# Second convolution's statistics: the low image of pair 13 measured by bn_stats on VectorE, not by a squared sum on ScalarE

## The chip, the cores and the metric

The kernel runs on one Trainium2 chip as one program on its eight cores. Every core computes both convolutions and their batch statistics for all 32 images (the statistics need the whole batch, and nothing is exchanged between cores), with its own four images placed first. Only for those four does it go on to the attention and the expert layers. The metric is device time of the slowest core in microseconds (us); the number for a kernel is the median of several executions.

## The reference, cut to what matters

```
out = conv3x3(binarize(x), binarize(w1))            # x: 32 x 128 x 28 x 28
out = clip(batchnorm_train(out, gamma1, beta1), -1, 1)
out = conv3x3(binarize(out), binarize(w2)) + x      # the residual
out = clip(batchnorm_train(out, gamma2, beta2), -1, 1)
  # batchnorm_train: mean and variance of a channel over 32 images x 784 pixels
t = tokens of out;  t = t + attention(layernorm(t));  t = t + experts(layernorm(t))
```

The change concerns the mean and variance of the second `batchnorm_train`. All 32 images, after the residual is added, enter into them, for each of the 128 channels (one channel on each partition).

## The kernel before, in words

**Pairs of images.** Two images are packed into one fp16 input of the convolution, a "high" one (odd, 2g+1) scaled by 2047 and a "low" one (even, 2g). There are sixteen pairs g = 0 to 15 (LAST = 15). TensorE runs 18 matmuls for a pair (L1319), into one of four PSUM slots (psA, psW, psF, psX in turn). ScalarE rounds the product to get the high image (`round_high`, L732) and writes it in fp16 (`keep_high`, L738). TensorE subtracts it in PSUM (`subtract_high`, L1328), and what is left is the low image.

**Residual and statistics of the second convolution.** VectorE adds the input to the high image (`high_residual`, L1063) and to the low image (`low_residual`, L1071), both in place in `xres`. The same instruction can also give the sum over the image (`accum_out`), which appears in the profile as a second short instruction, DVE_READ_ACCUMULATOR. ScalarE makes the sum of squares of the image (`residual_squares`, which calls L742: an ACTIVATE with Square, followed by an ACTIVATION_READ_ACCUMULATOR). An image measured in this way gives one triple (784, mean, 784 times variance) in `moments`. The other way is `half_moments` (L977): VectorE's bn_stats over half an image, 392 elements, which gives six numbers for a half; ScalarE has no part in it. Before the change the low images of pairs 0 and 15 are measured in this second way (four halves, `halves2 = 4`) and the other 30 images in the first (`summed2 = 30`). Pair 0's two bn_stats stand in VectorE's program at the end of the loop's round g = 8.

**Order around the end of the second convolution.** Each engine works through its own instructions in program order. VectorE's round g of the loop holds the low residual of pair g-1 and the high residual of pair g, and, up to g = 13, the packing of pair g+2. After the loop come the low residual of pair 15 in two halves, a bn_stats, `means` (L1007), a bn_stats, `centres` (L1013), and `spreads` (L1020), which waits until ScalarE has made all squared sums. Then come bn_aggr over all entries (L1025), an addition (L1026), the power -1/2 on GpSimd (L663), and the affine constants (L1028, L1029, L1101), which the batch norm of the core's own four images takes (L825 on ScalarE, L1130 on VectorE), followed by clips (L1135). With the first clip TensorE's window transposes begin (L1373).

ScalarE's round g holds the rounding of pair g, the squares of high image g-1, the fp16 copy of pair g, and the squares of low image g-2. After the last pair's roundings and copies it makes four squared sums in this order:

```
residual_squares(LAST - 1, 1)
residual_squares(LAST - 2, 0)
residual_squares(LAST - 1, 0)
residual_squares(LAST, 1)
```

Behind them in its program stand two scalings of expert weights (L822, L816) and then its part of the batch norm.

TensorE bridges the wait for the statistics with spare matmuls whose results nobody reads (`warm_up`, L1292): 22 behind the last subtraction and 9 after the variance is ready.

**Afterwards** all engines follow one written order of steps. For each of eight half images (chains) the weights of the experts are written to a buffer in HBM and read back broadcast over the partitions (`token_weights`, L585 and L591, on SP's queue); `weigh` (L1268) waits for that.

Of the kernel before, what the change touches and what calls it, by code (L numbers as in the profile page):

```python
# [34 lines left out]
IMAGES, SIDE = 32, 28  # L35
# [5 lines left out]
PAIRS = IMAGES // 2  # L41
LAST = PAIRS - 1
# [5 lines left out]
LOW_SUMMED = range(1, LAST - 2, 2)  # L48
# [165 lines left out]
def build(nc, x, w1, w2, gamma1, beta1, gamma2, beta2, Wt, Wx, bh, Wa, ba, router_w,  # L214
# [4 lines left out]
    with ExitStack() as ctx:  # L219
        def sb(name, shape, dt=F32):  # L220
            return ctx.enter_context(nc.sbuf_tensor(name, shape, dt))
# [4 lines left out]
        def sem(name):  # L226
            return ctx.enter_context(nc.semaphore(name))

        def shared(arena, at, shape, dt=F32):

            n = 1
            for s in shape[1:]:
                n *= s
            words = n if dt == F32 else (n + 1) // 2
            v = arena[0:shape[0], at:at + words]
            if dt != F32:
                v = v.bitcast(dt)[:, 0:n]
            if len(shape) == 3:
                v = v.rearrange("p (a b) -> p a b", b=shape[2])
            if len(shape) == 4:  # L240
                v = v.rearrange("p (a b c) -> p a b c", b=shape[2], c=shape[3])
            return v, at + words
# [31 lines left out]
        bnp = sb("bnp", [P, 4])  # L274
        bna = sb("bna", [P, 2, 2])
        bnv = sb("bnv", [P, 2, 5])
        halves1, halves2 = 2 * (PAIRS - len(LOW_SUMMED)), 4
        summed1, summed2 = PAIRS + len(LOW_SUMMED), IMAGES - 2
        stats = sb("stats", [P, halves1 * 6 + IMAGES * 3])
        moments = stats[:, halves1 * 6:].rearrange("p (m s) -> p m s", s=3)  # L280
        sums = sb("sums", [P, 2, IMAGES])
# [7 lines left out]
        xres, at = shared(arena, 0, [P, IMAGES, T])  # L289
        conv1, at = shared(arena, at, [P, IMAGES, T], F16)  # L290
        pads, at = shared(arena, at, [P, PAD_RING, PAD * PAD], F16)
        bits, at = shared(arena, at, [P, 2, 2 * T], F16)
        rounded, at = shared(arena, at, [P, 2, T])
        squares, at = shared(arena, at, [P, T], BF16)
        cw_bin, at = shared(arena, at, [P, P * TAPS], BF16)
        cw, at = shared(arena, at, [P, 2, TAPS * P], F16)
# [11 lines left out]
        at = QUAD * T  # L308
        tokens, at = shared(arena, at, [P, QUAD, T + 2 * EDGE])
        windows, at = shared(arena, at, [P, QUAD, NT * P])  # L310
        streams, at = shared(arena, at, [P, QUAD, T])
        h, at = shared(arena, at, [P, RING, RB * QW])
        q4, at = shared(arena, at, [P, QW])
        k4, at = shared(arena, at, [P, KW])
        sc, at = shared(arena, at, [P, HALF + 2 * EDGE])
        prob, at = shared(arena, at, [TILE, BATCHES, QUAD * HT * BAND])
        pmax, at = shared(arena, at, [TILE, QUAD * HT])
        psumr, at = shared(arena, at, [TILE, QUAD * HT])
        pinv, at = shared(arena, at, [TILE, QUAD * HT])
        wide, at = shared(arena, at, [TILE, 2, HT * WIN])  # L320
        wideT, at = shared(arena, at, [WIN, HT, TILE])
        sq, lsum, lvar = [], [], []
        for b in range(QUAD):
            for kept, shape in ((sq, [P, HT, P]), (lsum, [P, HT]), (lvar, [P, HT])):
                v, at = shared(arena, at, shape)
                kept.append(v)
        rstd, at = shared(arena, at, [P, BATCHES * QUAD, HT])
        rBs, at = shared(arena, at, [P, SPAN])
        sq2, at = shared(arena, at, [TOK, LT, P])
        lsum2, at = shared(arena, at, [TOK, LT])  # L330
        x2, at = shared(arena, at, [TOK, LT, P])
        lvar2, at = shared(arena, at, [TOK, 2, LT])
        rstd2, at = shared(arena, at, [TOK, 2, LT])
        x2T, at = shared(arena, at, [P, 2, HALF])
        xhl, at = shared(arena, at, [P, 2, 2 * HALF], F16)
        cT, at = shared(arena, at, [EXPERTS, 2, HALF])
        cTh, at = shared(arena, at, [STACK, 2, HALF], F16)
        tw, at = shared(arena, at, [TOK, LT, STACK])
        tw_high, at = shared(arena, at, [TOK, LT * EXPERTS], F16)
        top, at = shared(arena, at, [TOK, LT, EXPERTS])  # L340
        place, at = shared(arena, at, [TOK, LT, EXPERTS])
        place = place.bitcast(U32)
        chosen, at = shared(arena, at, [TOK, LT, 2, EXPERTS])
        tilt, at = shared(arena, at, [TOK, LT, 2, EXPERTS])
        gap, at = shared(arena, at, [TOK, LT, 2])
        gate, at = shared(arena, at, [TOK, LT, 2])
        spread, at = shared(arena, at, [P, SPREAD_RING, HALF * EXPERTS])
        hidden, at = shared(arena, at, [P, HIDDEN_RING, HALF])
        weighed, at = shared(arena, at, [P, WEIGHED_RING, HALF])
        halves, at = shared(arena, at, [P, SPLIT_RING, 2 * HALF], F16)  # L350
        t1h, at = shared(arena, at, [P, HALF], F16)
        t1l, at = shared(arena, at, [P, HALF], F16)
# [33 lines left out]
        s_resid = [sem("low_residual_added"), sem("high_residual_added")]  # L386
# [72 lines left out]
        def halves_of(v):  # L459
            return v.rearrange("p (b n) -> p b n", b=2)  # L460
# [4 lines left out]

        def sums_2(g, high):

            return g if high else LAST + g

        def split_at(v):  # L470

# [248 lines left out]
        def _(act):  # L720
# [20 lines left out]
            def square_sum(v, n):  # L741
                return a_.activation(squares, v, ACT.Square, accum_out=sums[:, 1, n:n + 1])  # L742
# [44 lines left out]
            def residual_squares(g, high):  # L787
                act.wait_ge(s_resid[high], 2 * g + 2)
                if squared[0]:
                    act.wait_ge(s_sums[1], squared[0])  # L790
                squared[0] += 1
                square_sum(xres[:, 2 * g + high, :], sums_2(g, high)).then_inc(s_sums[1], 1)
# [12 lines left out]
                round_high(1, LAST, side, side + 1)  # L805
                keep_high(1, LAST, side, side + 1)
            residual_squares(LAST - 1, 1)
            residual_squares(LAST - 2, 0)
            residual_squares(LAST - 1, 0)
            residual_squares(LAST, 1)  # L810

# [112 lines left out]
        def _(dve):  # L924
# [47 lines left out]
            def half_moments(ready, count, image, h):  # L972

                dve.wait_ge(ready, count)
                at = entry[0]
                entry[0] += 1
                return v_.bn_stats(stats[:, at * 6:at * 6 + 6], image[:, h * HALF:(h + 1) * HALF])  # L977
# [70 lines left out]
            def bits_of_conv1(g):  # L1048

                v_.tensor_scalar(bits[:, g % 2, :], conv1[:, 2 * g:2 * g + 2, :].rearrange("p a n -> p (a n)"),  # L1050
                                 bnv[:, 0, 2:3], bnv[:, 0, 3:4], ALU.mult, ALU.is_ge).then_inc(s_bits, 1)

            def place_high(g):

                dve.wait_ge(s_bits, PAIRS + 2 * g + 1)
                v_.tensor_scalar(bits[:, g % 2, T:], bits[:, g % 2, T:], HIGH, CENTRE, ALU.mult,
                                 ALU.subtract).then_inc(s_bits, 1)

            def high_residual(g):

                dve.wait_ge(s_rounded, 2 * (PAIRS + g) + 2)
                n, at = 2 * g + 1, sums_2(g, 1)
                v_.scalar_tensor_tensor(xres[:, n, :], rounded[:, g % 2, :], ROUND_EVEN, xres[:, n, :], ALU.subtract,  # L1063
                                        ALU.add, accum_out=sums[:, 0, at:at + 1]).then_inc(s_resid[1], 2)

            def low_residual(g, h0=0, h1=2):

                dve.wait_ge(s_lowps, 2 * g + h1)
                at = sums_2(g, 0)
                r = halves_of(xres[:, 2 * g, :])[:, h0:h1]  # L1070
                v_.scalar_tensor_tensor(r, conv_ps[g % SLOTS_A][:, h0:h1, 0:HALF], 1.0, r, ALU.mult, ALU.add,  # L1071
                                        accum_out=sums[:, 0, at:at + 1] if 0 < g < LAST else None).then_inc(s_resid[0], h1 - h0)

            for g in range(2):
                bits_of_conv1(g)
# [2 lines left out]
            for g in range(PAIRS):  # L1078
                if g + 2 < PAIRS:
                    bits_of_conv1(g + 2)  # L1080
                if g > 0:
                    low_residual(g - 1)
                if g + 2 < PAIRS:
                    place_high(g + 2)
                high_residual(g)
                if g + 2 < PAIRS:
                    pack(1, g + 2)
                if g == PAIRS // 2:
                    entry[0] = halves1 - halves2
                    for side in range(2):  # L1090
                        half_moments(s_resid[0], 2, xres[:, 0, :], side)
            for side in range(2):
                low_residual(LAST, side, side + 1)
            half_moments(s_resid[0], 2 * LAST + 1, xres[:, 2 * LAST, :], 0)
# [463 lines left out]
```

## Time and profile before

| | us |
|---|---|
| median of 3 runs (lowest to highest) | 290.41 (289.76 to 290.54) |
| the profiled execution's own time | 290.32 |
| its span on the slowest core, number 6 | 288.6 |
| spans of the eight cores | 286.0 to 288.6 |
| busy on core 6: TensorE / VectorE / ScalarE / GpSimd | 261.4 / 242.6 / 212.1 / 57.4 |

The profile shows one execution. The span runs from a core's first to its last instruction; the execution's own time is 1.72 us longer. In a timeline row the columns are start, duration, engine, line of the kernel, operation, output <- input, shapes, count and, in brackets, the idle time ahead of it with what ended it. Durations of neighbouring instructions of one engine can overlap a little, since the next one starts while the last results are still being written.

### The profile page before, as it was taken

Reading aid. Unit: us, or ns where it says so; the run is one execution under the profiler, and the core shown is the slowest. Engines: PE = TensorE matmul, PEld = TensorE weight load, DVE = VectorE, ACT = ScalarE, POOL = GpSimd, SP = SyncE. Lnnn points to the kernel's source line nnn. Section 1 sums busy time; section 2 is a strip of 40 time slices with the busy share of each in tenths; the row PEclk is TensorE's granted clock in tenths of the full one; section 3 lists DMA queues with packets and bytes.
Section 4 is the critical chain, followed back from the end, with each engine's and each line's share of the span. In section 5 each row is a group of like instructions: output and inputs, shape, how many; then the busy total and the mean of one; then the engine's idle time right before and its main releaser. Section 6 shows DMA issues by size and latency. Waiting matters only on the chain.

```text
span 288.6 us, 5082 instructions; the slowest of 8 cores (286.0 to 288.6 us)
## 1 busy us (share of the span) xinstructions
PE 261.4 (91%) x1671; PEld 152.6 (53%) x1671; DVE 242.6 (84%) x597; ACT 212.1 (73%) x396; POOL 57.4 (20%) x72
## 2 busy tenths in 40 slices
PE   6499999998999999987887687889999999999995
PEld 2255555564555555544652243465665657666552
DVE  1448999997799999966899899788879889897884
ACT  1139999895279999998689589779775757856852
POOL 8200000003200000001756368131052110103000
PEclk9999999999999999999999979999999999999999
DMA  6999999100000000000000000071616344541670
GB/s 160 294 330 324 324 318 319 33 0 2 0 0 5 0 0 2 0 0 5 0 3 0 0 2 0 2 217 20 215 16 239 94 160 150 185 172 26 231 279 28
DMA packets 11786, 30.00 MB, mean 104 GB/s; under 512 B 2184, under 2 KB 5360, under 8 KB 11760
## 3 DMA queue, kind: packets, MB, share of 16 engines
q1 hardware_dynamic: 11760, 29.69, 31.8%
q8 instruction: 13, 0.21, 0.3%
q14 instruction: 13, 0.11, 0.1%
HBM read 27.98 MB, written 1.71 MB: 103 GB/s over the span
## 4 chain that ended last, share of the span: by engine, by line
PE 59%; DVE 12%; ACT 11%; DMA 8%; issue 6%; POOL 3%; DVEq 0%; SPq 0%; ACTq 0%; POOLq 0%
PE psA L1319 10%; PE psX L1527 8%; PE psF L1319 6%; PE psW L1319 6%; PE psX L1319 6%; DMA arena<-token_weights 4%; ACT arena L845 3%; DMA arena<-in_x_dram 3%; ACT arena L742 2%; PE psA L1453 2%; PE psA L1502 1%; PE psF L1418 1%; DVE arena L525 1%; PE psX L1502 1%; PE psX L1504 1%
## 5 line engine op out<-in xcount | busy, mean ns | idle before, releaser
L742 ACT ACTIVATE arena<-arena 128x784 bf16<-128x784 f32 (+1 forms) x52 | 44.0, 847 | 0.4
L1527 PE MATMUL psX<-arena,w2f 128*128 128x392 f32 x92 | 37.4, 504 | 0.2 <-DVE arena L1268 0.2
L1268 DVE TENSOR_TENSOR arena<-arena 128x392 f32<-128x392 f32 x64 | 34.4, 566 | 2.5 <-issue 0.8
L1319 PE MATMUL psA<-arena 128*128 128x392 f16 x144 | 28.4, 355 | 5.6 <-DVE arena L959 5.6
L738 ACT ACTIVATE arena<-arena 128x784 f16<-128x784 f32 (+1 forms) x34 | 27.5, 810 | 0.4
L845 ACT ACTIVATE arena<-arena,bh 128x1568 f32<-128x1568 f32 x16 | 24.6, 1594 | 1.7 <-DVE arena L525 1.7
L1319 PE MATMUL psX<-arena 128*128 128x392 f16 x144 | 25.8, 332 | 0.1
L1319 PE MATMUL psW<-arena 128*128 128x392 f16 x144 | 25.8, 332 | 0.0
L1319 PE MATMUL psF<-arena 128*128 128x392 f16 x144 | 25.8, 332 | 0.0
L663 POOL TENSOR_TENSOR bnv<-bnv,neg_half 128x1 f32<-128x1 f32 x2 | 1.2, 576 | 118.7 <-DVE bnv L1026 118.7
L1319 PEld LDWEIGHTS psA<-arena 128*128 128x128 f16 x144 | 14.6, 103 | 18.2 <-issue 8.9
L917 ACT ACTIVATE arena<-psA,rwT 128x392 f32<-128x392 f32 x32 | 18.7, 583 | 3.2 <-DVE arena L1268 1.6
L917 ACT ACTIVATE arena<-psX,rwT 128x392 f32<-128x392 f32 x32 | 18.6, 582 | 2.5 <-PE psX L1504 2.5
L713 POOL TENSOR_TENSOR arena<-arena,neg_half 98x4 f32<-98x4 f32 x8 | 9.3, 1159 | 54.3 <-DVE arena L1207 54.2
L1319 PEld LDWEIGHTS psX<-arena 128*128 128x128 f16 x144 | 13.9, 97 | 10.8 <-DVE arena L959 0.5
L1319 PEld LDWEIGHTS psW<-arena 128*128 128x128 f16 x144 | 14.0, 97 | 10.5 <-issue 0.2
L1319 PEld LDWEIGHTS psF<-arena 128*128 128x128 f16 x144 | 14.0, 97 | 10.4
L732 ACT ACTIVATE arena<-psA 128x784 f32<-128x784 f32 x8 | 6.6, 826 | 17.5 <-PE psA L1319 17.0
L1527 PEld LDWEIGHTS psX<-arena,w2f 128*128 128x128 f32 x92 | 15.8, 190 | 6.2 <-issue 1.2
L959 DVE TENSOR_TENSOR arena<-arena 128x784 f16<-128x784 f16 x32 | 18.3, 572 | 0.6
L1063 DVE SCALAR_TENSOR_TENSOR arena<-arena 128x784 f32<-128x784 f32 x16 | 15.5, 969 | 1.0 <-ACT arena L732 1.0
L1418 PE MATMUL psF<-arena,wa 128*32 128x392 f32 x128 | 13.8, 509 | 2.6 <-ACT arena L845 2.6
(220 smaller groups left out, 603.9 us busy)
## 6 DMA issues: line engine op xcount, KB each, us to landing
arena<-in_x_dram SPq DMA_DIRECT2D x16, 784.0 KB, 18.9
arena<-token_weights SPq DMA_DIRECT2D x16, 784.0 KB, 7.4
out_dram<-arena SPq DMA_DIRECT2D x8, 196.0 KB, 8.1
arena<-in_L_conv_w_dram SPq DMA_DIRECT2D x2, 576.0 KB, 13.1
w1f<-in_L_ffn_w_dram SPq DMA_DIRECT2D x1, 512.0 KB, 17.2
w2f<-in_L_ffn_w_dram SPq DMA_DIRECT2D x1, 512.0 KB, 17.5
token_weights<-arena SPq DMA_DIRECT2D x8, 12.2 KB
bh<-in_L_attn_bh_dram SPq DMA_DIRECT2D x4, 0.1 KB
```

The lines of the kernel that those rows point to most:

```text
L713: g_.tensor_tensor(rstd2[:, n % 2, :], lvar2[:, n % 2, :], neg_half[0:TOK, 0:LT], ALU.pow).then_inc(s_rstd2, 1)
L732: a_.activation(halves_of(rounded[:, g % 2, :])[:, h0:h1], conv_ps[g % SLOTS_A][:, h0:h1, 0:HALF], ACT.Copy, scale=1.0 / HIGH, bias=ROUND_ ...
L738: a_.activation(halves_of(conv1[:, 2 * g + 1, :])[:, h0:h1], halves_of(rounded[:, g % 2, :])[:, h0:h1], ACT.Copy, bias=-ROUND_EVEN, accum_ ...
L742: return a_.activation(squares, v, ACT.Square, accum_out=sums[:, 1, n:n + 1])
L845: a_.activation(v, v, ACT.Tanh, bias=bh4[:, 0:1]).then_inc(s_tanh, 1)
L917: a_.activation(hidden[:, v % HIDDEN_RING, :], up[v % 2][:, 0:HALF], ACT.Gelu, bias=rwT[:, 1, j:j + 1], scale=1.0 / W_SCALE).then_inc(s_ge ...
L959: v_.tensor_tensor(img(pads[:, n % PAD_RING, :])[:, 1:1 + SIDE, 1:1 + SIDE], rows_of(bits[:, g % 2, 0:T]), rows_of(bits[:, g % 2, T:]), AL ...
L1063: v_.scalar_tensor_tensor(xres[:, n, :], rounded[:, g % 2, :], ROUND_EVEN, xres[:, n, :], ALU.subtract, ALU.add, accum_out=sums[:, 0, at:a ...
L1268: v_.tensor_tensor(weighed[:, v % WEIGHED_RING, :], hidden[:, v % HIDDEN_RING, :], spread[:, b % SPREAD_RING, j * HALF:(j + 1) * HALF], AL ...
L1319: ins = mm(dst[:, b, 0:HALF], cw[:, c, k * P:(k + 1) * P], pad[:, b * ROWS + k // 3:b * ROWS + k // 3 + ROWS, k % 3:k % 3 + SIDE], start=( ...
L1418: ins = mm(psF[COLS * c:COLS * (c + 1), 0, 0:HALF], w_, h[:, (BLOCKS * b + j) % RING, at_:at_ + HALF], start=(j == 0), stop=(j == BLOCKS - 1))
L1527: mm(acc[:, 0:HALF], w2f[:, j, :], weighed[:, v % WEIGHED_RING, :], start=False, stop=(j == EXPERTS - 1)).then_inc(s_down, 1)
```

## The change

VectorE makes two bn_stats on the low image of pair 13 (LAST - 2), at the end of the loop's round g = 14. Its sum is no longer collected in `low_residual`, and `residual_squares(LAST - 2, 0)` is gone from ScalarE's tail. The counts follow: six halves and 29 summed images. `sums_2` closes the gap in the numbering, and the six half entries still end at `halves1`, so nothing else moves in memory.

```diff
-        halves1, halves2 = 2 * (PAIRS - len(LOW_SUMMED)), 4
-        summed1, summed2 = PAIRS + len(LOW_SUMMED), IMAGES - 2
+        halves1, halves2 = 2 * (PAIRS - len(LOW_SUMMED)), 6
+        summed1, summed2 = PAIRS + len(LOW_SUMMED), IMAGES - 3
...
-            return g if high else LAST + g
+            return g if high else LAST + g - (g == LAST - 1)
...
             residual_squares(LAST - 1, 1)
-            residual_squares(LAST - 2, 0)
             residual_squares(LAST - 1, 0)
             residual_squares(LAST, 1)
...
-                                        accum_out=sums[:, 0, at:at + 1] if 0 < g < LAST else None).then_inc(s_resid[0], h1 - h0)
+                                        accum_out=sums[:, 0, at:at + 1] if g not in (0, LAST - 2, LAST) else None).then_inc(s_resid[0], h1 - h0)
...
                     for side in range(2):
                         half_moments(s_resid[0], 2, xres[:, 0, :], side)
+                if g == LAST - 1:
+                    for side in range(2):
+                        half_moments(s_resid[0], 2 * LAST - 2, xres[:, 2 * (LAST - 2), :], side)
```

## Rows read from the trace of the kernel before

**Rows 1.** Busy window, core 6: length, PE, PEld, DVE, ACT, POOL busy (count), clock, DMA.
```profile
122.00:132.00 10.00, 8.75 (x52) 4.84 (x51) 6.73 (x17) 9.52 (x20) 0.00 (x0) 1.00 0.00 0
```

**Rows 2.** Chain of waits, core 6, end of second convolution: start, length, what.
```profile
131.39 0.96 ACT arena L742 x2
...
132.38 0.21 DVE stats L1020
...
132.61 0.68 DVE bna L1025
...
133.55 0.59 POOL bnv L663
```

**Rows 3.** Timeline of ScalarE, core 6: the tail.
```profile
129.31 0.86 ACT L742 ACTIVATE arena<-arena 128x784 bf16<-128x784 f32 x1
...
130.35 0.86 ACT L742 ACTIVATE arena<-arena 128x784 bf16<-128x784 f32 x1
...
131.39 0.86 ACT L742 ACTIVATE arena<-arena 128x784 bf16<-128x784 f32 x1
...
134.80 2.53 ACT L825 ACTIVATE arena<-arena,bnv 128x416 f32<-128x416 f32 x4 [0.56 <-DVE bnv L1101]
```

**Rows 4.** Timeline of VectorE, core 6: rounds 14 and 15 and the tail.
```profile
123.56 0.97 DVE L1071 SCALAR_TENSOR_TENSOR arena<-psW,arena 128x784 f32<-128x784 f32 x1 [0.75 <-PE psW L1328]
124.46 0.08 DVE L1071 DVE_READ_ACCUMULATOR arena<-psW,arena 128x1 f32 x1
124.46 0.97 DVE L1063 SCALAR_TENSOR_TENSOR arena<-arena 128x784 f32<-128x784 f32 x1
...
126.95 0.97 DVE L1071 SCALAR_TENSOR_TENSOR arena<-psF,arena 128x784 f32<-128x784 f32 x1 [1.51 <-PE psF L1328]
...
127.92 0.97 DVE L1063 SCALAR_TENSOR_TENSOR arena<-arena 128x784 f32<-128x784 f32 x1
...
130.80 0.19 DVE L1013 TENSOR_TENSOR stats<-stats,sums 128x30 f32<-128x30 f32 x1
132.38 0.20 DVE L1020 TENSOR_TENSOR stats<-sums,stats 128x30 f32<-128x30 f32 x1 [1.39 <-ACT arena L742]
```

**Rows 5.** The same timeline at pair 0's two bn_stats.
```profile
105.51 1.03 DVE L977 BATCH_NORM_STATS2 stats<-arena 128x6 f32<-128x392 f32 x2
```

**Rows 6.** Groups by line and form, VectorE: both bn_aggr; count, busy us, mean ns, idle.
```profile
L1025 DVE BATCH_NORM_AGGREGATE bna<-stats 128x2 f32<-128x186 f32 x1 | 1.0, 994 | 0.0
L1025 DVE BATCH_NORM_AGGREGATE bna<-stats 128x2 f32<-128x114 f32 x1 | 0.7, 669 | 0.0
```

**Rows 7.** Timeline of TensorE, core 6: around the statistics.
```profile
128.61 3.81 PE L1292 MATMUL psW<-arena,ident 128*128 128x392 f16 x22
133.53 1.67 PE L1292 MATMUL psW<-arena,ident 128*128 128x392 f16 x9 [1.10 <-DVE bnv L1026]
135.63 2.05 PE L1373 MATMUL psA<-centre,arena 128*128 128x128 f32 x16 [0.44 <-DVE arena L1135]
```

**Rows 8.** Half-microsecond busy windows where the clock falls: core 6, then core 1.
```profile
167.50:168.00 0.50, 0.50 (x4) 0.26 (x3) 0.50 (x1) 0.36 (x1) 0.50 (x1) 0.62 0.00 0
...
165.00:165.50 0.50, 0.50 (x5) 0.36 (x4) 0.50 (x1) 0.39 (x2) 0.50 (x1) 0.58 0.00 0
```

**Rows 9.** Timeline of TensorE around it: core 6, then core 1.
```profile
166.68 0.60 PE L1440 MATMUL psW<-ident,arena 112*128 112x112 f32 x4 [2.46 <-POOL arena L704]
...
171.62 1.13 PE L1453 MATMUL psA<-arena 128*128 128x104 f32 x8
...
164.73 0.72 PE L1440 MATMUL psW<-ident,arena 112*128 112x112 f32 x4 [2.47 <-POOL arena L704]
...
169.73 1.13 PE L1453 MATMUL psA<-arena 128*128 128x104 f32 x8
```

**Rows 10.** Tile token_weights, core 6; then its second read on the chain of waits.
```profile
DMA to landing us min/median/max: 5.4/7.4/8.9
...
225.80 6.30 DMA arena<-token_weights
```

## The prediction

> **What bounds the kernel now.** I read the spans of the cores first, then the busy windows over the last stage of the second convolution, then the chain of waits through it, and last the timelines of the three engines there.
>
> In the window from 122 to 132 us ScalarE is busy for 9.52 of 10 us, TensorE for 8.75 and VectorE for 6.73 [rows 1]. So the end of this stage is ScalarE's. The chain of waits says the same, link by link [rows 2]: ScalarE's last squared sum (131.39, 0.96 us with its accumulator read) releases `spreads` on VectorE at 132.38, then come bn_aggr (0.68), and the power on GpSimd (133.55). The reader should see in VectorE's timeline that `spreads` had been waiting: `centres` ends at 130.80 + 0.19 = 130.99, and the row of `spreads` has 1.39 us of idle time in front of it, ended by ScalarE [rows 4]. What follows (power, constants, batch norm, clip, first transpose) is a chain of single steps that no other engine can shorten, and the first transpose at 135.63 waits for a clip [rows 7]. Up to there, a microsecond taken from ScalarE's tail is a microsecond of the kernel, until VectorE's own tail becomes the later one.
>
> **ScalarE loses one pass.** The four last squared sums start about 1.04 us apart: 129.31, 130.35, 131.39 [rows 3]. The one at 129.31 is the low image of pair 13, the one taken out. The two behind it move up by 1.04 us if their inputs are there. Low image 14 would be squared from 129.31; its residual on VectorE runs from 126.95 for 0.97 us, to 127.92. High image 15 would be squared from 130.35; its residual runs from 127.92 for 0.97 us, to 128.89 [rows 4]. Both are over a microsecond early, so no new wait arises. The last sum starts at 130.35 in place of 131.39, and `spreads` can start at 132.38 - 1.04 = 131.34. That is -1.04.
>
> **VectorE gains two operations and loses a short one.** The pair of bn_stats stands behind the high residual of pair 14, which starts at 124.46 and takes 0.97 us. The next instruction is the low residual of pair 14, which starts at 126.95 after 1.51 us of idle time, because it waits for TensorE's subtraction [rows 4]. Two bn_stats over 392 fp32 elements took 1.03 us as a pair at pair 0 [rows 5]. Their own wait, for the low residual of pair 13 (from 123.56, 0.97 us), is over before they are reached. They run from about 125.44 to 126.47, or from 125.52 to 126.55 if the accumulator read ahead of them takes its full 0.08 us. So 0.4 to 0.5 us of the idle stretch is left, and they cost nothing. What hides them is TensorE's work on pair 15, which goes on meanwhile. If that cover were gone, they would cost VectorE up to 1.03 us: its tail would end at 132.02 in place of 130.99, which is later than the new 131.34. The accumulator read of pair 13 that goes (0.08 us, at 124.46 [rows 4]) gains nothing, as it too lies ahead of a wait.
>
> Behind the two new operations on VectorE are queued the low residual of pair 14, the high one of pair 15, and the two halves of low image 15 with their bn_stats. ScalarE's squares of pair 14 and 15 wait for the first two of these; with 0.4 us to spare none is touched.
>
> A rule speaks against this edit. The Trainium skill, in "VectorE: DVE Perf Modes", section "Rules for kernel authors", advises to lower the number of VectorE operations, since each pays its own drain whatever is done about semaphores; here that number rises by one. By the rule, counted at full price, the pair would cost 1.03 - 0.08 = 0.95 us and nearly cancel the gain; by the rows it costs nothing, since the 1.51 us stand idle.
>
> **The aggregation grows.** bn_aggr reads 4 x 6 + 30 x 3 = 114 numbers before, and 6 x 6 + 29 x 3 = 123 after. It took 669 ns for 114 and 994 ns for the first convolution's 186 [rows 6], which is 4.5 ns a number, so nine more cost 0.04 us. The bounds are 0 and 0.33 us (the whole step to 186); I take 0.04, as the size is close to the lower row. `means`, `centres` and `spreads` work on 29 columns in place of 30, which I count as nothing.
>
> **What moves along.** ScalarE reaches its two weight scalings 1.04 us earlier and then waits for the batch norm's constants, as it does now with 0.56 us of idle time [rows 3]; since the constants come 1.00 us earlier, that wait stays at about 0.6 us. TensorE's 22 spare matmuls end at 128.61 + 3.81 = 132.42. The variance that lets the other nine start comes at 133.53 - 1.00 = 132.53, so its gap of 1.10 us shrinks to 0.1. The nine take 1.67 us and end at 134.20, ahead of the first transpose at 135.63 - 1.00 = 134.63 [rows 7]. So TensorE doesn't become late, but this margin is nearly used up: a further gain of that size would wait for the 22 spare matmuls.
>
> **The sum.** -1.04 + 0.04 = -1.00 us on every step from the aggregation on. All cores run the same program, so the slowest one (core 6) moves like the others. From the execution's own 290.32 us this gives 289.32. The median of the runs stands 0.09 us above that execution, and with it I get 289.41, rounded to 289.4. If the growth of bn_aggr takes its upper bound, the sum is -0.71; with growth of nothing it is -1.04.
>
> **The clock later on.** There is one place behind the tail at which TensorE's granted clock falls to its lower level (1.2 GHz): after the wait of 2.46 us ahead of L1440. On core 6 it falls some 1.0 us behind the start of L1440, in the window from 167.5 to 168 (mean 0.62), and on core 1 some 0.4 us behind it, in the window from 165 to 165.5 (mean 0.58) [rows 8, 9]. The time from L1440 to L1453 is 171.62 - 166.68 = 4.94 us on core 6 and 169.73 - 164.73 = 5.00 us on core 1 [rows 9]. So where in that stretch the fall lands is worth 0.06 us, either way, and I add it to the range only. The Trainium skill, in "TensorE: Matmul & The Clock Gate", section "What's actually happening", says that the gate's observation runs freely and does not restart with a kernel; by it, a shift of 1 us can place the fall elsewhere in the work, as the two cores show, and the sum would be -0.94 to -1.06.
>
> **The rivals.**
>
> *The pair of bn_stats isn't hidden, and VectorE's tail becomes the bound.* It would need them to be served behind the idle stretch, or to take much longer than at pair 0. VectorE's tail then ends at 130.99 + 1.03 = 132.02 and `spreads` starts at about 132.05 in place of 132.38: a gain of 0.33 - 0.04 = 0.29 us, 290.1. For it: VectorE's slack at the end is only 0.35 us (131.34 - 130.99). Against it: the idle stretch has half a microsecond more than they need, and their input is long finished.
>
> *The gain is given back later.* Behind the attention the kernel waits for the token weights that go through HBM. One such read is on the chain with 6.30 us; from issue to landing the reads take between 5.4 and 8.9 us, with a median of 7.4 [rows 10]. If reads on the chain land 1.0 us later relative to the work than now, the time is as before, 290.4. For it: on such reads the other cores' traffic bears. Against it: all cores shift by the same 1.00 us, so their traffic keeps its order.
>
> *Slower.* The same place, but beyond its break-even. From 1.0 us of extra landing time on the chain the change makes the kernel slower. If that read goes from the median to the longest landing seen, it costs 8.9 - 7.4 = 1.5 us, which gives -1.0 + 1.5 = +0.5, 290.9. Against it speaks the same as above, and that the longest is one of sixteen on this core.
>
> *The change doesn't do what it says.* ScalarE might then make as many squared sums as before; but the call is gone, and `spreads` waits for 29 in place of 30, so I give it nothing.
>
> **How the numbers follow.** Forecast (-1.00 us, 289.4): 0.75, with a range of its own from 289.0 to 289.8 (the bounds above, and the spread of the median, as the three runs lie between 289.76 and 290.54). VectorE as the bound (290.1): 0.08. Given back (290.4): 0.10. Slower (290.9): 0.07. A measurement of this kernel can tell a change from none at about 0.3%, here 0.87 us. The forecast lies only 0.13 us beyond that, so about a quarter of it falls within: faster 0.56, same 0.19 + 0.08 + 0.10 = 0.37, slower 0.07. For 8 in 10 the range goes from 288.8, a little below the forecast's own, to 290.3, which takes in the first rival.
>
> **What would show each step right or wrong.** ScalarE's tail has three squared sums in place of four behind its last copies, 1.04 us apart, with no wait among them. The two bn_stats lie between the high residual of pair 14 and the low one, whose idle time falls from 1.51 to about 0.5 us. The idle time ahead of `spreads` falls from 1.39 to about 0.35 us and is still ended by ScalarE; were it gone, or ended by VectorE, the first rival is at work. bn_aggr takes about 0.71 us. TensorE's gap ahead of the nine spare matmuls falls to about 0.1 us. The first transpose starts 1.00 us earlier relative to the end of the last convolution matmul, and the time from it to the end of the span stays as it was on each core; if it is longer by 1 us, the second rival has taken the gain. The prediction is wrong if the median stays above 290.1 or falls below 288.8.

## The result and the profile after

The changed kernel takes 289.32 us (median of 15 runs) beside 290.57 us for the kernel before (15 runs on the same chip). The ratio, worked out from the runs in the faster of the chip's two states and not from the two medians, is 0.995, with a 95% interval from 0.9931 to 0.9968. Timed once more, later, it is 289.34 beside 290.62 us, 0.9964 (0.9945 to 0.9984). The forecast was 289.4 us, a ratio of 0.9966, which lies in both intervals, in the first one near its end. The medians lie 1.25 us apart, a little more than the 1.00 us of the sum; where the rest may come from is told below.

The chain of waits through the end of the second convolution, slowest core (core 0 in this execution), start, length, what:

```profile
130.00 0.96 ACT arena L742 x2
...
130.98 0.21 DVE stats L1019
...
131.22 0.72 DVE bna L1024
...
132.20 0.59 POOL bnv L663
...
134.28 2.05 PE psA L1375 x16
```

It is the chain of [rows 2] link by link: ScalarE's last squared sum still releases VectorE. ScalarE's timeline shows the three sums that are left, 1.02 and 1.04 us apart, beside 1.04 us in [rows 3], and its wait for the constants:

```profile
127.94 0.84 ACT L742 ACTIVATE arena<-arena 128x784 bf16<-128x784 f32 x1
...
128.96 0.86 ACT L742 ACTIVATE arena<-arena 128x784 bf16<-128x784 f32 x1
...
130.00 0.86 ACT L742 ACTIVATE arena<-arena 128x784 bf16<-128x784 f32 x1
...
133.45 2.53 ACT L824 ACTIVATE arena<-arena,bnv 128x416 f32<-128x416 f32 x4 [0.61 <-DVE bnv L1103]
```

VectorE's timeline, to be read against [rows 4] and [rows 5]; in brackets the idle time ahead of a row:

```profile
123.21 0.97 DVE L1070 SCALAR_TENSOR_TENSOR arena<-psW,arena 128x784 f32<-128x784 f32 x1 [0.75 <-PE psW L1330]
124.10 0.97 DVE L1062 SCALAR_TENSOR_TENSOR arena<-arena 128x784 f32<-128x784 f32 x1
124.99 0.09 DVE L1062 DVE_READ_ACCUMULATOR arena<-arena 128x1 f32 x1
124.99 1.03 DVE L976 BATCH_NORM_STATS2 stats<-arena 128x6 f32<-128x392 f32 x2
126.60 0.97 DVE L1070 SCALAR_TENSOR_TENSOR arena<-psF,arena 128x784 f32<-128x784 f32 x1 [0.57 <-PE psF L1330]
...
130.45 0.18 DVE L1012 TENSOR_TENSOR stats<-stats,sums 128x29 f32<-128x29 f32 x1
130.98 0.20 DVE L1019 TENSOR_TENSOR stats<-sums,stats 128x29 f32<-128x29 f32 x1 [0.35 <-ACT arena L742]
131.22 0.71 DVE L1024 BATCH_NORM_AGGREGATE bna<-stats 128x2 f32<-128x123 f32 x1
```

The two bn_stats take 1.03 us of what had been 1.51 us of idle time, 0.57 us are left, and the low residual of pair 14 is released by TensorE as before. The idle time ahead of `spreads` has fallen from 1.39 to 0.35 us and is still ended by ScalarE.

Because the cores start their convolutions at different times, I read all stages as distances on one core. The first column runs from the start of the last matmul of the last subtraction (L1330 in the changed kernel) to the end of ScalarE's last sum. "bn_aggr to bn_aggr" is the time from the start of the first convolution's to the start of the second's; the next column runs on to the first window transposes. Medians over the eight cores, which agree within 0.03 us (all in us):

| kernel | last subtraction to end of ScalarE's sums | bn_aggr to bn_aggr | bn_aggr to transposes |
|---|---|---|---|
| before | 3.91 | 64.60 | 3.02 |
| changed | 2.87 | 63.56 | 3.06 |
| moments alone | 3.91 | 64.60 | 3.02 |
| square removed alone | 2.87 | 63.56 | 3.01 |
| pair uncovered | 2.87 | 64.25 | 3.06 |
| one more image | 2.87 | 63.23 | 3.10 |
| balanced tail | 2.87 | 63.38 | 3.11 |
| four more spare | 2.87 | 63.57 | 3.06 |
| changed again | 2.87 | 63.56 | 3.06 |
| one more, delayed | 2.87 | 64.43 | 3.10 |
| before, delayed | 3.91 | 65.45 | 3.02 |

So the change is -1.04 in the second column and +0.04 in the third, -1.00 us, on every core. The two profiled executions differ by more, 288.6 to 286.7 us on their slowest cores: the slowest core's first bn_aggr starts at 68.01 before and 67.66 after (-0.35, ahead of all that was changed), then come the -1.04 and +0.04, and from the transposes to the end it is 152.98 and 152.38 (-0.60). A single execution's span is a poor judge of 1 us here.

### The profile page after: what moved, and what is told of

The parts are those of the page before. It is cut to its first block, busy times and chain, and to the rows that moved or that the text cites. A ratio compares the mean times of both kernels' runs of the same rounds, so it can differ in the third digit from the quotient of the medians.

```text
span 286.7 us, 5080 instructions; the slowest of 8 cores (283.8 to 286.7 us)
## 1 busy us (share of the span) xinstructions
PE 260.0 (91%) x1671; PEld 152.2 (53%) x1671; DVE 243.8 (85%) x598; ACT 211.0 (74%) x394; POOL 57.9 (20%) x72
## 4 chain that ended last, share of the span: by engine, by line
PE 62%; DVE 12%; ACT 11%; issue 6%; POOL 5%; DMA 3%; DVEq 0%; ACTq 0%; POOLq 0%
PE psA L1321 10%; PE psX L1529 9%; PE psF L1321 6%; PE psW L1321 6%; PE psX L1321 6%; ACT arena L844 4%; PE psA L1455 2%; DVE arena L525 2%; DMA arena<-token_weights 2%; PE psA L1504 2%; ACT arena L742 2%; PE psA L1506 2%; PE psA L1505 2%; PE psX L1504 2%; PE psX L1506 2%
## 5 line engine op out<-in xcount | busy, mean ns | idle before, releaser
L742 ACT ACTIVATE arena<-arena 128x784 bf16<-128x784 f32 (+1 forms) x51 | 43.2, 847 | 0.3
```

## The experiments

**The two bn_stats alone.** The kernel before with the pair added on VectorE, its results left in a spare tile; the squares stay.

```diff
+        spare = sb("spare", [P, 12])
...
+                if g == LAST - 1:
+                    for side in range(2):
+                        dve.wait_ge(s_resid[0], 2 * LAST - 2)
+                        v_.bn_stats(spare[:, side * 6:side * 6 + 6], xres[:, 2 * (LAST - 2), side * HALF:(side + 1) * HALF])
```

> The kernel before, with the two bn_stats on low image 13 added on VectorE behind round 14 and their result written to a spare tile that nobody reads; ScalarE still makes all four squared sums. My theory (the pair lies in VectorE's idle stretch): the idle time ahead of the low residual of pair 14 falls from 1.51 to about 0.5 us, that residual starts no later, the idle time ahead of the wait for the squared sums stays at 1.39 us, the time from the first convolution's bn_aggr to the second's stays at 64.60 us, and the whole stays within 0.3 us of the kernel before. Rival (each further VectorE operation is paid for): VectorE's tail ends up to 1.03 us later, so the idle time ahead of the wait falls to about 0.4 us, with the whole unchanged still, because that wait covers it.

Measured: 290.82 us, ratio 1.0016 (0.9978 to 1.0054). VectorE's timeline on the slowest core:

```profile
123.67 1.03 DVE L1096 BATCH_NORM_STATS2 spare<-arena 128x6 f32<-128x392 f32 x2
125.26 0.97 DVE L1072 SCALAR_TENSOR_TENSOR arena<-psF,arena 128x784 f32<-128x784 f32 x1 [0.56 <-PE psF L1333]
...
130.68 0.20 DVE L1021 TENSOR_TENSOR stats<-sums,stats 128x30 f32<-128x30 f32 x1 [1.39 <-ACT arena L743]
```

The pair eats idle time in front of the low residual and nothing behind it: the 1.39 us ahead of `spreads` are untouched. The rival is out.

**The squared sum removed alone.** The changed kernel without the pair: against the kernel before, the sums of low image 13 are gone on both engines and nothing takes their place, so the statistics leave this image out. Cut to what matters, against the kernel before:

```diff
-        summed1, summed2 = PAIRS + len(LOW_SUMMED), IMAGES - 2
+        summed1, summed2 = PAIRS + len(LOW_SUMMED), IMAGES - 3
...
-            residual_squares(LAST - 2, 0)
```

> The kernel before without the squared sum of low image 13 and without anything in its place, so the statistics of the second batch norm leave this image out. My theory (all of the gain is ScalarE's removed pass, and the pair of bn_stats costs nothing): the same as the changed kernel, that is 63.56 us from bn_aggr to bn_aggr, but for a bn_aggr of 111 numbers, about 0.05 us shorter than that over 123; the whole some 1.05 us below the kernel before. Rival (the pair costs part of the gain in the changed kernel): this one gains more than the changed kernel, up to 1.39 us, that is 63.2 us from bn_aggr to bn_aggr.

Measured: 289.15 us, ratio 0.9943 (0.9914 to 0.9972), and 63.56 us from bn_aggr to bn_aggr, the same as the changed kernel. With the pair absent the idle time ahead of the low residual is back at 1.52 us, while that ahead of `spreads` is 0.35 us, as in the changed kernel:

```profile
127.49 0.97 DVE L1070 SCALAR_TENSOR_TENSOR arena<-psF,arena 128x784 f32<-128x784 f32 x1 [1.52 <-PE psF L1327]
...
131.88 0.20 DVE L1019 TENSOR_TENSOR stats<-sums,stats 128x29 f32<-128x29 f32 x1 [0.35 <-ACT arena L742]
132.11 0.66 DVE L1024 BATCH_NORM_AGGREGATE bna<-stats 128x2 f32<-128x111 f32 x1
```

The pair costs the changed kernel nothing but the longer bn_aggr (0.66 here for 111 numbers, 0.71 there for 123).

**The pair without its cover.** The changed kernel, with the pair behind the low residual of pair 15.

```diff
-                if g == LAST - 1:
-                    for side in range(2):
-                        half_moments(s_resid[0], 2 * LAST - 2, xres[:, 2 * (LAST - 2), :], side)
             for side in range(2):
                 low_residual(LAST, side, side + 1)
+            for side in range(2):
+                half_moments(s_resid[0], 2 * LAST - 2, xres[:, 2 * (LAST - 2), :], side)
```

> The changed kernel with the two bn_stats moved from the end of round 14 to behind the low residual of pair 15, where VectorE has no idle stretch. My theory (the place is what makes them free): VectorE's tail ends 1.03 us later and becomes the bound, the wait for the squared sums has no idle time in front of it any more, and the time from bn_aggr to bn_aggr is 64.60 - 0.33 = 64.27 us in place of 63.56; of the gain of 1.00 us some 0.29 are left. Rival (VectorE's place does not matter, only ScalarE's count of passes): 63.56 us as in the changed kernel, 1.00 us gained.

Measured: 290.14 us, ratio 0.999 (0.9955 to 1.0025), and 64.25 us from bn_aggr to bn_aggr. VectorE's timeline has no bracket ahead of `spreads`: nothing is waited for there any more, VectorE itself is the bound.

```profile
129.12 1.49 DVE L976 BATCH_NORM_STATS2 stats<-arena 128x6 f32<-128x392 f32 x3
...
131.08 0.18 DVE L1012 TENSOR_TENSOR stats<-stats,sums 128x29 f32<-128x29 f32 x1
131.36 0.20 DVE L1019 TENSOR_TENSOR stats<-sums,stats 128x29 f32<-128x29 f32 x1
```

Of the 1.04 us that ScalarE gives, 0.69 are lost (64.25 - 63.56). The same two operations, some 4 us later in VectorE's program, cost most of the gain.

**One more image.** Pair 12's low image too goes to VectorE, at the end of round 13.

```diff
-        halves1, halves2 = 2 * (PAIRS - len(LOW_SUMMED)), 6
-        summed1, summed2 = PAIRS + len(LOW_SUMMED), IMAGES - 3
+        halves1, halves2 = 2 * (PAIRS - len(LOW_SUMMED)), 8
+        summed1, summed2 = PAIRS + len(LOW_SUMMED), IMAGES - 4
...
-                if g > 2:
+                if 2 < g < LAST - 1:
                     residual_squares(g - 2, 0)
...
-                if g == LAST - 1:
+                if g in (LAST - 2, LAST - 1):
                     for side in range(2):
-                        half_moments(s_resid[0], 2 * LAST - 2, xres[:, 2 * (LAST - 2), :], side)
+                        half_moments(s_resid[0], 2 * g, xres[:, 2 * (g - 1), :], side)
```

> The changed kernel with one more low image, that of pair 12, measured by two bn_stats on VectorE (at the end of round 13) in place of ScalarE's squared sum. My theory (after the change VectorE's tail is only 0.35 us behind ScalarE's): ScalarE's last sum ends up to 1.04 us earlier again, but the wait for the sums now ends on VectorE itself, with no idle time in front of it, and the time from bn_aggr to bn_aggr falls by only 0.35 us to 63.21 us; bn_aggr grows by another 0.04 us, so the whole is 0.31 us below the changed kernel, 1.31 us below the kernel before. The two bn_stats of pair 12 find only 0.75 us of idle time and push the low residual of pair 13 back by about 0.3 us, which the idle time behind it takes up. Rival 1 (ScalarE still sets the end): another full 1.04 us, 62.52 us. Rival 2 (VectorE is full and the push reaches its tail): no gain or a loss against the changed kernel, 63.56 us or more.

Measured: 289.0 us, ratio 0.9957 (0.993 to 0.9983), 63.23 us from bn_aggr to bn_aggr and 3.10 on to the transposes. VectorE's timeline:

```profile
121.84 1.03 DVE L976 BATCH_NORM_STATS2 stats<-arena 128x6 f32<-128x392 f32 x2
122.78 0.95 DVE L1070 SCALAR_TENSOR_TENSOR arena<-psW,arena 128x784 f32<-128x784 f32 x1
...
126.08 0.97 DVE L1070 SCALAR_TENSOR_TENSOR arena<-psF,arena 128x784 f32<-128x784 f32 x1 [0.50 <-PE psF L1330]
...
130.14 0.20 DVE L1019 TENSOR_TENSOR stats<-sums,stats 128x28 f32<-128x28 f32 x1
```

The end of ScalarE's timeline:

```profile
128.71 0.86 ACT L742 ACTIVATE arena<-arena 128x784 bf16<-128x784 f32 x1
129.47 0.19 ACT L742 ACTIVATION_READ_ACCUMULATOR arena<-arena 128x1 f32 x1
```

ScalarE is done at 129.66, 0.48 us before `spreads` starts. My theory held: the second image gives 0.33 us (63.56 to 63.23), not another 1.04. Less 0.04 for bn_aggr it is 0.29 us better than the changed kernel in the trace; by the times the two can't be told apart (their intervals overlap).

**A balanced tail.** On top of that, the order around pair 15 is changed on three engines.

```diff
             for g in range(LAST):
                 conv(1, g)
                 if g > 0:
                     subtract_high(g - 1)
+            conv(1, LAST, (0,))
+            subtract_high(LAST - 1)
+            conv(1, LAST, (1,))
...
+                if g == LAST - 1:
+                    keep_high(1, g)
                 if g > 0:
                     residual_squares(g - 1, 1)
-                keep_high(1, g)
+                if g < LAST - 1:
+                    keep_high(1, g)
...
+                if g == LAST:
+                    for side in range(2):
+                        half_moments(s_resid[0], 2 * LAST - 2, xres[:, 2 * (LAST - 2), :], side)
                 high_residual(g)
```

> The kernel with one more image (pair 12 also on VectorE), and the order around pair 15 changed so that VectorE's tail starts earlier: TensorE subtracts high image 14 between the two halves of pair 15's convolution, ScalarE writes the fp16 copy of high image 14 ahead of the squares of high image 13, and VectorE does the low residual of pair 14 ahead of pair 13's two bn_stats. My theory (the end of the stage is the later of ScalarE's and VectorE's tails, now 0.48 us apart): VectorE's tail ends some 0.5 us earlier, ScalarE's some 0.2 us later, as the second half of pair 15's convolution is 0.33 us later; ScalarE's last sum sets the end again, and the time from bn_aggr to bn_aggr is about 63.0 us, 0.25 us below the kernel with one more image and 1.6 us below the kernel before. Rival (TensorE's order is what holds VectorE and the split costs it a stall): TensorE waits between the two halves, all of pair 15 comes later, and the time is 63.2 us or more.

Measured: 289.29 us, ratio 0.9958 (0.9942 to 0.9975), and 63.38 us, 0.15 worse than with one more image alone. The rival was right. TensorE's timeline:

```profile
123.71 1.69 PE L1327 MATMUL psX<-arena 128*128 128x392 f16 x9
125.49 0.51 PE L1336 MATMUL psF<-arena,minus_high 128*128 128x392 f16 x2
125.83 1.69 PE L1327 MATMUL psX<-arena 128*128 128x392 f16 x9
```

A row of ScalarE's timeline:

```profile
127.56 0.50 ACT L732 ACTIVATE arena<-psX 128x392 f32<-128x392 f32 x1 [0.34 <-PE psX L1327]
```

And one of VectorE's:

```profile
131.58 0.20 DVE L1022 TENSOR_TENSOR stats<-sums,stats 128x28 f32<-128x28 f32 x1 [0.36 <-ACT arena L742]
```

The two halves of pair 15's convolution start 2.12 us apart, where each takes some 1.5, so the second half comes 0.6 us later and not 0.33: TensorE waited a moment for the copy. ScalarE then stands idle for 0.34 us in front of the second half's rounding, and it sets the end again (0.36 us ahead of `spreads`).

**Four more spare matmuls.** The changed kernel with 26 in place of 22 ahead of the variance.

```diff
-WARM_UP = (12, 22, 20, 12)
+WARM_UP = (12, 26, 20, 12)
```

> The changed kernel with 26 in place of 22 spare matmuls ahead of the variance. My theory (TensorE has 0.1 us left ahead of the nine spare matmuls and 0.44 us ahead of the first transpose): four more at 0.17 us add 0.69 us, 0.2 us more than both gaps hold, so that the first transposes start 0.2 us later, 3.06 + 0.2 = 3.3 us after bn_aggr. Rival (the spare matmuls lie in a wait whatever their number): 3.06 us, as in the changed kernel.

Measured in a single execution: 289.45 us, and the transposes start 3.06 us after bn_aggr, not 3.3. TensorE's timeline of the changed kernel:

```profile
128.26 5.58 PE L1294 MATMUL psW<-arena,ident 128*128 128x392 f16 x31
134.28 2.05 PE L1375 MATMUL psA<-centre,arena 128*128 128x128 f32 x16 [0.44 <-DVE arena L1137]
```

And of this one:

```profile
129.06 5.97 PE L1294 MATMUL psW<-arena,ident 128*128 128x392 f16 x35
135.08 2.05 PE L1375 MATMUL psA<-centre,arena 128*128 128x128 f32 x16
```

Here 35 spare matmuls run without a stop in 5.97 us and end 0.05 us ahead of the transposes. They just fit: one takes 0.165 us in a row of them ((3.81 - 1.67) / 13 by [rows 7]), so 31 alone would take 5.97 - 0.66 = 5.31 us, and 0.27 us of TensorE's time were free within the 5.58 us, where I had worked out 0.1.

**The changed kernel again**, unedited, on the chip of the last two.

> The changed kernel once more, beside the balanced one on the same chip. My theory (the whole gain is the 1.00 us of the tail): 63.56 us from bn_aggr to bn_aggr, 3.06 us from there to the first transposes, and a time 1.0 us below the kernel before, with an interval that holds 0.9966. Rival (something later gains as well): a time 1.4 us or more below it, with an interval that lies below 0.9966.

Measured: 289.34 us, ratio 0.9964 (0.9945 to 0.9984), 63.56 and 3.06 us in the stages. The interval holds 0.9966, as my theory wants.

**Two delayed kernels**, for the clock (below). The kernel with one more image with three bn_stats behind `centres` that nobody reads, and the kernel before with five:

```diff
             centres(summed2)
+            for i in range(3):
+                v_.bn_stats(spare[:, 6 * i:6 * i + 6], xres[:, 2 * LAST, 0:HALF])
```

> The kernel with one more image, with three bn_stats whose results nobody reads put on VectorE ahead of the wait for the squared sums, so that all that follows the statistics moves back by 1.43 us, to where it stands in the kernel before (63.23 + 1.43 = 64.66 us from bn_aggr to bn_aggr). The question is the fall of TensorE's clock behind the wait ahead of L1440 (4.8 to 5.0 us from there to L1453 with a fall, 4.4 without). So far it came on 15 of 16 core records with an unchanged tail, on 17 of 32 with a tail 1.0 us shorter, and on 1 of 16 with one 1.2 or 1.3 us shorter. Theory A (the distance from the convolutions to that wait decides): falls on at least 6 of 8 cores again. Theory B (the fall is chance, or goes with the other order of work around pair 12 to 15, not with the distance): at most 3 of 8, as in the kernel with one more image.

> The kernel before with five bn_stats whose results nobody reads put on VectorE ahead of the wait for the squared sums. VectorE's tail ends 2.38 us later, of which its idle time of 1.39 us takes up all but 0.99 us, so the time from bn_aggr to bn_aggr is 65.6 us. Theory A (the distance from the convolutions to the wait ahead of L1440 decides whether the clock falls there): another distance, another share than 15 of 16 may come; I expect falls on at least 6 of 8, since the share rose with the distance so far. Theory B (chance): the share of all records so far, some 4 of 8.

Measured in a single execution each: 289.54 and 291.19 us; the delays are 1.20 and 0.85 us, less than the 1.43 and 0.99 I had set, as the first of the operations starts in the wait behind `centres`. The clock falls on 8 of 8 cores in the first, which decides for theory A against the 1 of 8 of the same order of work undelayed; and on 5 of 8 in the second, which misses theory A's count of at least 6 and lies near theory B's 4, so it decides nothing.

## Why the prediction was right, and where it was not

*ScalarE loses one pass* (-1.04): 3.91 - 2.87 = 1.04 us from the last subtraction to its last sum, and no new wait among the three that are left.

*The pair is hidden*: shown three ways, by the pair alone, the square alone, and the pair uncovered. The idle time left is 0.57 us, not 0.4 to 0.5, since the next instruction starts 0.08 us before the row ahead of it ends, which I had counted in full. The rule that I weighed against the trace (the Trainium skill, "VectorE: DVE Perf Modes", section "Rules for kernel authors": fewer VectorE operations) is borne out where VectorE has no idle time, with 0.69 us lost, and is without effect where it has 1.51.

*bn_aggr grows by 0.04*: 0.67 to 0.71 us, and 3.02 to 3.06 us to the transposes.

*The sum*, -1.00: 64.60 + 3.02 = 67.62 before, 63.56 + 3.06 = 66.62 after. That the time itself is met within 0.1 us is luck in part: the forecast counted from 290.41 us, and the kernel before took 290.57 us beside the changed one.

*The time behind the first transpose* did not stay as it was on each core, as the forecast had asked for: between the two profiled executions it changed by -1.11 to +0.35 us, core by core. The clock, below, and the pairs of cores, in the last section, have a part in that.

*TensorE's margin ahead of the nine spare matmuls* was missed. The gap itself came out as forecast: between the end of the 22nd matmul's row and the start of the next one's it is 0.10 us. But I took it for all that was left, and rows of matmuls overlap: in a row of them the next one starts some 0.17 us before the row ahead of it ends, so 0.27 us were free. So the sentence that a further gain of that size would wait for the spare matmuls fell too. With one more image the row of 22 starts 0.77 us earlier relative to the first bn_aggr, as ScalarE comes to pair 15 sooner, and the gap even grew, to 0.60 us.

*The clock later on* was missed as well. I priced it at 0.06 us, by two cores that both had the fall in the stretch from L1440 to L1453. I had not asked whether it could stay out. TensorE's timeline of that stretch, changed kernel, core 0 (L1442 and L1455 are the lines then named L1440 and L1453):

```profile
165.34 0.60 PE L1442 MATMUL psW<-ident,arena 112*128 112x112 f32 x4 [2.47 <-POOL arena L704]
165.78 2.15 PE L1294 MATMUL psA<-w1hl,ident 128*128 128x392 f16 x12
168.95 0.87 PE L1420 MATMUL psF<-arena,wa 128*32 128x392 f32 x8 [1.01 <-ACT arena L844]
169.74 1.13 PE L1455 MATMUL psA<-arena 128*128 128x104 f32 x8
```

The same on core 2:

```profile
164.33 0.60 PE L1442 MATMUL psW<-ident,arena 112*128 112x112 f32 x4 [2.46 <-POOL arena L704]
164.77 3.66 PE L1294 MATMUL psA<-w1hl,ident 128*128 128x392 f16 x12
...
169.27 1.13 PE L1455 MATMUL psA<-arena 128*128 128x104 f32 x8
```

On core 0 the spare matmuls run at the upper level (12 in 2.15 us) and the stretch takes 4.40 us, with TensorE then waiting 1.01 us for ScalarE; on core 2 the clock has fallen to the lower one (12 in 3.66 us) and the stretch takes 4.94 us, as in [rows 9]. Of the 0.5 us some 0.3 are left at the end of the kernel: among cores whose neighbour does not disturb them (next section) the rest of the kernel takes 152.0 us without the fall and 152.3 us with it.

And the fall comes less often after the change. Counted on the eight cores of each profiled execution, against the distance from the first bn_aggr to the transposes:

| kernels | distance, us | cores with the fall |
|---|---|---|
| before, delayed | 68.47 | 5 of 8 |
| before; moments alone | 67.62 | 15 of 16 |
| one more, delayed | 67.53 | 8 of 8 |
| pair uncovered | 67.31 | 6 of 8 |
| changed; changed again; four more spare | 66.62 | 13 of 24 |
| square removed alone | 66.57 | 4 of 8 |
| balanced tail | 66.49 | 1 of 8 |
| one more image | 66.33 | 1 of 8 |

The timed executions agree, in a coarser number. The granted clock, mean over all cores, is 0.985 for the kernel before (51 executions), 0.985 with the moments alone (10), 0.986 with the pair uncovered (9), and 0.988 for the changed kernel (14, and 12 the second time), the square removed alone (9) and one more image (11). It is 0.988 for the balanced tail (7) as well. This mean also takes in a stretch at the lower level near the start of the kernel, and it does not tell the kernels with 1 of 8 from those with about half, so it cannot stand for the count. By the counts the fall went from 15 of 16 records to 13 of 24, four in ten fewer; at 0.3 us each that is some 0.12 us in the mean over cores, an estimate. That goes part of the way from the 1.00 us of the sum to medians 1.25 and 1.28 us apart, but the times are too coarse to prove it, and how much of it reaches the slowest core no run shows.

The traces show where the fall stands. On the 53 of 88 cores that have it, it starts 98.2 to 99.9 us behind the core's own first bn_aggr, while the work that it hits moves: L1440 starts 98.67 us behind that bn_aggr before the change, 97.67 us after it and 97.39 us with one more image. So the fall comes 0.1 to 1.2 us behind the start of L1440 in the kernel before and 0.5 to 1.4 us behind it in the changed one, and on no core of any kernel does it come in this stretch more than 1.5 us behind that start. I read this so: a shorter tail draws the work ahead of the moments at which the clock can fall, until the fall stays out. Nor do the spared cores look like chance: a later fall, behind the kernel's last matmuls, starts 120.95 to 122.36 us behind L1440 on 33 of the 35 cores without the fall at L1440, and on none of the 46 cores that have both falls. The Trainium skill says, in "TensorE: Matmul & The Clock Gate", section "What's actually happening", that the gate's observation runs freely and does not restart with a kernel. The traces agree so far as the fall did not move with the work around it. Why its moments keep to a stretch of 1.7 us behind the first bn_aggr no run shows.

*The rivals.* VectorE as the bound did not come, and its price was right: 0.29 us of gain forecast, 67.62 - 67.31 = 0.31 us measured where the pair is uncovered. Of the gain being given back by the token weights there is no sign in the times; the forecast's words on them, that the cores' order is kept, are looked at in the last section.

## What to carry to other kernels

Read off, for both engines of a trade, the idle time ahead of the next wait and not the busy share: moved work costs nothing where it lands in an idle stretch that holds it (1.51 us here), it gains at most the time for which the other engine is waited for (1.39 us here), and the next piece is worth only what is left of that, 0.35 us here. Place decides, since the same two operations 4 us later cost 0.69 us. Where a clock fall stands near, ask also whether a shift can make it vanish, count it over all cores and kernels rather than two, and read where it starts.

## What the runs showed of the hardware that was not expected

The scatter of this kernel's time is larger than the change, and much of it goes with how close two neighbouring cores run. The time from the first transposes to the end lies between 151.9 and 154.8 us, with the same instructions. Over eleven profiled executions with four pairs of cores each (0 and 1, 2 and 3, and so on), by how far apart the two start their transposes, each counted from its own first instruction (that the two begin together is assumed, as the traces have no common clock):

| apart by | pairs | slower core of the pair, us (median) | faster core, us (median) |
|---|---|---|---|
| under 0.75 us | 16 | 153.1 to 154.8 (153.7) | 152.0 to 152.4 (152.1) |
| 0.75 to 1.45 us | 10 | 152.6 to 153.5 (153.2) | 152.0 to 152.5 (152.3) |
| over 1.45 us | 18 | 152.1 to 153.0 (152.4) | 151.9 to 152.4 (152.0) |

In 25 of the 26 pairs less than 1.45 us apart, the one that starts later is the slower. Neighbours of different pairs (1 and 2, 3 and 4, 5 and 6) show nothing of the kind: of 23 such neighbours less than 1.45 us apart the later one is the slower in 10. What it waits for can be seen in the kernel with one more image, whose cores 6 and 7 start 0.10 us apart and take 152.1 and 154.8 us. The times from issue to landing of the reads of the token weights, core 6 and then core 7:

```profile
DMA to landing us min/median/max: 4.5/6.3/9.8
...
DMA to landing us min/median/max: 6.1/7.9/9.3
```

The last such write and read on core 7's chain of waits:

```profile
267.34 2.97 DMA token_weights<-arena
...
270.32 4.41 DMA arena<-token_weights
```

On the other core the median is 1.6 us shorter, and no such transfer is on its chain. The Trainium skill, in "HBM Reference", section "Specifications (TRN2)", says that the two cores of a domain share its bandwidth; the rows agree with that, if each of these pairs is one domain. This is a correlation, as no run set the distance of two cores on purpose. How far apart they are is fixed ahead of the first bn_aggr, as the stages from there to the transposes agree within 0.03 us on all cores, and it differs from execution to execution, so it adds to the scatter of every kernel here.
